# Attention and a mixture of experts: expert rows in units of 128 instead of blocks of 256

**Trace summary.** The page is one execution under the profiler, slowest core; times in us unless marked ns, Lnnn a source line. Parts: engine busy times, 40 slices in busy tenths (PEclk is TensorE's granted clock), DMA queues, the critical chain, the costliest instruction groups (busy, mean ns, idle before and its releaser), DMA issues.

```text
span 1138.9 us, 26307 instructions
## 1 busy us (share of the span) xinstructions
PE 999.7 (88%) x7659; PEld 730.9 (64%) x7660; DVE 723.6 (64%) x1862; ACT 578.4 (51%) x1289; POOL 367.4 (32%) x536
## 2 busy tenths in 40 slices
PE   5688889888898879798998998979998999898995
PEld 3233434444443437677777886868877888787884
DVE  5765777777786655555775765656555765665753
ACT  2135555555554664233535655555554664655652
POOL 5200121435426352073001433333333333333332
PEclk9779999999999999998999999999999999999998
DMA  5524325344432222177433434244243442433232
GB/s 156 137 70 105 89 61 133 92 108 132 125 94 77 80 80 86 47 244 267 147 112 122 120 49 123 40 121 121 47 108 61 116 126 38 122 56 103 47 49 29
DMA packets 105808, 114.98 MB, mean 101 GB/s; under 512 B 20092, under 2 KB 97864, under 8 KB 105552
## 3 DMA queue, kind: packets, MB, share of 16 engines
q1 hardware_dynamic: 85072, 66.08, 21.5%
q0 software_dynamic: 20064, 47.20, 17.1%
q10 hardware_dynamic: 560, 0.53, 0.1%
HBM read 73.64 MB, written 37.25 MB: 97 GB/s over the span
## 4 chain that ended last, share of the span: by engine, by line
PE 40%; issue 7%; DMA 4%; DVE 2%; ACTq 1%; ACT 1%; SPq 1%; POOL 1%; DVEq 0%; POOLq 0%
PE ff_psH L2171 24%; PE ff_psY L2182 14%; DMA ff_xrow<-expert_in 2%; PE ff_psX L2156 2%; DMA out_dram<-ff_ysc,ff_trow 1%; DMA ff_xrow<-xn 1%; ACTq L1952 1%; DVE ff_actl L2366 0%; DVE ff_actf L2373 0%; DVE ff_ysb L2437 0%; ACT ff_ysc L2282 0%; SPq L1952 0%; POOL out_dram L2140 0%; ACT ff_wx L2257 0%; DMA out_dram<-ff_x 0%
## 5 line engine op out<-in xcount | busy, mean ns | idle before, releaser
L2171 PE MATMUL ff_psH<-xh,ff_wx 128*128 128x256 f16 x1872 | 323.9, 278 | 27.6 <-issue 22.8
L2171 PE MATMUL ff_psH<-xl,ff_wx 128*128 128x256 f16 x936 | 259.9, 278 | 0.0
L1122 DVE TENSOR_REDUCE fast_negm<-fast_psS 128x2 f32<-128x512 f32 x256 | 169.5, 686 | 88.7 <-PE fast_psS L513 87.1
L2171 PEld LDWEIGHTS ff_psH<-xh,ff_wx 128*128 128x128 f16 x1872 | 186.3, 100 | 57.5 <-issue 25.2
L884 ACT ACTIVATE fast_PT<-fast_psT 128x512 f32<-128x512 f32 x256 | 145.8, 598 | 74.3 <-PE fast_psT L545 74.0
L2140 POOL DMA_INDIRECT out_dram<-ff_ysc,ff_trow x78 | 123.5, 1583 | 172.3 <-ACT ff_ysc L2282 145.4
L2373 DVE SCALAR_TENSOR_TENSOR ff_actf<-ff_psH,ff_b1a,ff_gel 128x256 f32<-128x256 f32 x234 | 112.5, 481 | 91.3 <-ACT ff_gel L2236 91.1
L2182 PE MATMUL ff_psY<-ff_wx,ff_acth 128*128 128x256 f16 x936 | 155.4, 273 | 0.0
L2236 ACT ACTIVATE ff_gel<-ff_psH,ff_b1g 128x256 f32<-128x256 f32 x234 | 109.5, 468 | 63.4 <-PE ff_psH L2171 52.6
L2231 ACT ACTIVATE ff_acth<-ff_actf 128x256 f16<-128x256 f32 x282 | 115.5, 410 | 27.5 <-DVE ff_actf L2373 25.2
L2182 PE MATMUL ff_psY<-ff_wx,ff_actl 128*128 128x256 f16 x468 | 127.6, 273 | 0.0
(11 more groups left out here) (260 smaller groups left out, 1618.2 us busy)
## 6 DMA issues: line engine op xcount, KB each, us to landing
ff_st<-in_L_ffn_We_dram POOLq DMA_DIRECT2D x12, 1536.0 KB, 7.2
ff_xrow<-expert_in SPq DMA_DIRECT2D x40, 256.0 KB
ff_st<-in_L_ffn_We_dram POOLq DMA_DIRECT2D x12, 768.0 KB, 8.6
fast_Qs<-qstk SPq DMA_DIRECT2D x48, 128.0 KB
fast_xbuf<-in_x_dram SPq DMA_DIRECT2D x8, 512.0 KB, 5.0
fast_words<-in_mask_BxSxS_bk_dram SPq DMA_DIRECT2D x8, 512.0 KB, 3.8
fast_xres<-in_x_dram SPq DMA_DIRECT2D x8, 512.0 KB, 4.1
out_dram<-fast_x1s SPq DMA_DIRECT2D x8, 512.0 KB, 5.1
```

The costliest lines, as they stand in the source:

```text
L1122: nc.vector.tensor_reduce(negm[:, two(b), t, 2 * p:2 * p + 2], src, AX.X, ALU.max, negate=True).then_inc(sem["max_done"], 1)
L2171: mm = nc.tensor.matmul(psH[j % stage.banks][:, half * NB:(half + 1) * NB], a[:, dt, lo:lo + P], x[:, dt, :], start=(dt == 0 and i == 0), ...
```

**Old kernel.**

| | before |
|---|---|
| time, median of 3 (lowest to highest) | 1140.84 us (1138.48 to 1143.28) |
| profiled execution: time / span | 1140.49 us / 1138.9 us |
| PE busy | 999.7 us, 88% |
| DVE busy | 723.6 us, 64% |
| ACT busy | 578.4 us, 51% |
| POOL busy | 367.4 us, 32% |
| granted TensorE clock, mean | 0.965 |
| chain that ended last: first / second product of blocks | 24% / 14% of the span |

**Computes.**

```python
x = x + attention(layernorm(x), ctx_1024, mask)     # x: 8 x 512 x 256, 16 heads
xf = layernorm(x).reshape(4096, 256)
ys = geglu(xf @ Ws1 + bs1) @ Ws2 + bs2              # shared part, width 512
top_val, top_idx = top_k((xf @ Wr + br) / 1.5, 2)   # two of E = 12 experts
top_w = softmax(top_val)
for e in range(12):                                 # width 768; geglu(a, g) = a * gelu(g)
    yE[e] = geglu(xf @ We1[e] + be1[e]) @ We2[e] + be2[e]
out = x + ys + sum_e yE[e] * w[:, e]                # w is zero for experts not chosen
```

**Change tried.** Experts are worked through in units of UN = 128 rows, two units in one loop iteration, the second under its own branch. The first product of a unit uses six PSUM banks (the four of before, the bank of the biases and the second one of the second product), one for each of the six pairs. High and low halves are made in four groups of pairs (2, 2, 1, 1). Weight pieces go beside every other pair, three in a unit, so over the first four units. A unit has one scatter; its scaled rows lie in one of two buffers, and GpSimd waits for the scatter of the unit before ahead of its own row numbers rather than behind each scatter. Tables, spare rows and zero rows are sized by 128; two lists of spare rows are made where there were six. The order of the terms of the first product is changed so that the low half of the rows comes last.

```diff
+UN = P
+NUNIT = (2 * N + E * (UN - 1)) // UN
-FEW = 4
+FEW = 8
+EACH = 3
+SPLITS = ((0, 1), (2, 3), (4,), (5,))
-SEEN = 4
-LISTS = [(0, 0), (0, 1), (1, 0), (1, 1), (1, 2), (1, 3)]
+SEEN = 2
+LISTS = [(0, 0), (0, 1)]
...
+    psE = psH + [psB, psY[1]]
...
+            def pair(t):
                 with eng.If(t < n):
...
+                    own(t, 0)
+                    with eng.If(t + 1 < n):
+                        own(t + 1, 1)
...
+                lead = PIECES // EACH
+                with eng.Fori(0, lead // 2) as p:
+                    def beside(k):
+                        def at_pair(j):
+                            if j % 2:
+                                piece(e + 1, half + (1 + u), 1 - u, at, p * (2 * EACH) + (k * EACH + j // 2), j == 1)
+                        return at_pair
...
+        def add_rows(e, u, k, n, beside):
...
-            nc.gpsimd.tensor_copy(taken[:], target[:])
-            nc.gpsimd.tensor_copy(trow[:], target[:]).then_inc(expert.sem["t_set"], 1)
+            nc.gpsimd.tensor_copy(taken[:], target[:]).then_inc(expert.sem["t_set"], 1)
             expert.until(pool, "t_set", of(expert, "t_set", n, 1), alone=True)
-            expert.until(pool, "w_set", of(expert, "w_set", n, 1), alone=True)
+            expert.until(pool, "added", of(expert, "added", n), alone=True)
+            nc.gpsimd.tensor_copy(trow[:], target[:]).then_inc(expert.sem["t_link"], 1)
+            expert.until(pool, "t_link", of(expert, "t_link", n, 3), alone=True)
             expert.until(pool, "y_scaled", of(expert, "y_scaled", n, 1), alone=True)
-            for j in range(NBT):
-                pool.indirect_dma_start(out=out_rows, out_offset=bass.IndirectOffsetOnAxis(ap=trow[:, j:j + 1], axis=0),
-                                        in_=ysc[:, j, :], in_offset=None, bounds_check=N - 1,
-                                        compute_op=ALU.add).then_inc(expert.sem["added"], 16)
-            expert.until(pool, "added", of(expert, "added", n, 16 * NBT), alone=True)
-            pool.sem_inc(expert.sem["row_done"], 1)
+            pool.indirect_dma_start(out=out_rows, out_offset=bass.IndirectOffsetOnAxis(ap=trow[:], axis=0), in_=ysc[:, k, :],
+                                    in_offset=None, bounds_check=N - 1, compute_op=ALU.add).then_inc(expert.sem["added"], 16)
...
+        def expert_unit(e, u, k, n, beside):            # TensorE
+            (wa, wb) = (w1[u], w2[u])
+            expert.until(pe, "xl", of(expert, "xl", n, 1))
+            for j in range(EX_PAIRS):
+                expert.until(pe, "act", of(expert, "act", n - 1, j + 1))
...
+                for half in range(2):
+                    lo = (half * EX_PAIRS + j) * P
+                    terms = [(a, dt, x) for x, a in ((xh, wa[0]), (xh, wa[1]), (xl, wa[0])) for dt in range(DT)]
+                    for i, (a, dt, x) in enumerate(terms):
+                        mm = nc.tensor.matmul(psE[j][:, half * UN:(half + 1) * UN], a[:, dt, lo:lo + P], x[:, dt, 0:UN],
+                                              start=(i == 0), stop=(i == len(terms) - 1))
+                mm.then_inc(expert.sem["h_mm"], 1)
+            row_transposes(expert, n + 1)
+            expert.until(pe, "y_ready", of(expert, "y_ready", n))
+            for s, these in enumerate(SPLITS):
+                expert.until(pe, "actl", of(expert, "actl", n, s + 1))
+                for j in these:
+                    for i, (a, x) in enumerate([(acth, wb[0]), (acth, wb[1]), (actl, wb[0])]):
+                        mm = nc.tensor.matmul(psY[0][:, 0:D], a[:, j, 0:UN], x[:, j, :], start=(j == 0 and i == 0),
+                                              stop=(j == EX_PAIRS - 1 and i == 2))
+            mm.then_inc(expert.sem["y_mm"], 1)
...
+        def expert_unit(e, u, k, n, beside):            # ScalarE
+            def high(s):
+                lo, hi = SPLITS[s][0], SPLITS[s][-1] + 1
+                expert.until(act, "act", of(expert, "act", n, hi))
+                if s == 0:
+                    expert.until(act, "y_mm", of(expert, "y_mm", n))
+                nc.scalar.activation(acth[:, lo:hi, 0:UN], products[:, lo // 2, lo % 2:lo % 2 + hi - lo, :], ACT.Copy)\
+                    .then_inc(expert.sem["acth"], 1)
+
+            for j in range(EX_PAIRS):
+                expert.until(act, "act", of(expert, "act", n, j - 1))
+                expert.until(act, "h_mm", of(expert, "h_mm", n, j + 1))
+                nc.scalar.activation(gel[:, j % 2, 0:UN], psE[j][:, UN:2 * UN], ACT.Gelu, bias=b1g[:, j:j + 1])\
+                    .then_inc(expert.sem["gelu"], 1)
+                if j in (2, 4, 5):
+                    high((2, 4, 5).index(j))
+                if beside:
+                    beside(j)
+            row_high(expert, n + 1)
+            high(3)
             expert.until(act, "y_ready", of(expert, "y_ready", n, 1))
             expert.until(act, "w_set", of(expert, "w_set", n, 1))
-            expert.until(act, "row_done", of(expert, "row_done", n))
...
+            expert.until(act, "added", of(expert, "added", n - k))
+            nc.scalar.activation(ysc[:, k, :], ysb[:], ACT.Copy, scale=wrow[:]).then_inc(expert.sem["y_scaled"], 1)
...
+        def expert_unit(e, u, k, n, beside):            # VectorE
+            def low(s):
+                lo, hi = SPLITS[s][0], SPLITS[s][-1] + 1
+                expert.until(dve, "acth", of(expert, "acth", n, s + 1))
+                if s == 0:
+                    expert.until(dve, "y_mm", of(expert, "y_mm", n))
+                nc.vector.tensor_tensor(actl[:, lo:hi, 0:UN], products[:, lo // 2, lo % 2:lo % 2 + hi - lo, :],
+                                        acth[:, lo:hi, 0:UN], ALU.subtract).then_inc(expert.sem["actl"], 1)
+
+            for j in range(EX_PAIRS):
+                if j % 2 == 0:
+                    expert.until(dve, "actl", of(expert, "actl", n - 1, len(SPLITS) if j == 4 else j // 2 + 1))
+                expert.until(dve, "gelu", of(expert, "gelu", n, j + 1))
+                nc.vector.scalar_tensor_tensor(products[:, j // 2, j % 2, :], psE[j][:, 0:UN], b1a[:, j:j + 1],
+                                               gel[:, j % 2, 0:UN], ALU.add, ALU.mult).then_inc(expert.sem["act"], 1)
+                if j in (2, 4):
+                    low((2, 4).index(j))
                 row_weights(n, j)
                 if beside:
                     beside(j)
...
+            low(2)
+            row_low(expert, n + 1)
+            low(3)
+            expert.until(dve, "y_mm", of(expert, "y_mm", n, 1))
+            expert.until(dve, "y_scaled", of(expert, "y_scaled", n))
+            nc.vector.tensor_tensor(ysb[:], psY[0][:, 0:D], b2[:, bass.ds(e, 1), :].rearrange("p o d -> p (o d)"),
+                                    ALU.add).then_inc(expert.sem["y_ready"], 1)
```

More of the change, by code:

```diff
@@ L1833, in __init__ @@
         else:
-            self.per.update(meta_loaded=16, w_link=1, w_set=1, t_link=2, t_set=1, y_scaled=1, added=16 * NBT, row_done=1)
-        self.ahead = {n: 0 if n == "added" else v for n, v in self.per.items()}
+            self.per.update(meta_loaded=16, w_link=1, w_set=1, t_link=3, t_set=1, y_scaled=1, added=16, acth=len(SPLITS), actl=len(SPLITS))
+        self.ahead = dict(self.per)
         self.passed = passed or ctx.enter_context(nc.semaphore(f"{name}_passed"))
@@ L1887, in feed_forward @@
     tokf = sb("tokf", [P, SEEN], FP32)
-    spare = sb("spare", [P, E, NBT], FP32)
+    spare = sb("spare", [P, E, 1], FP32)
     ratio = sb("ratio", [P, LEFT * QT], FP32)
@@ L1915, in feed_forward @@
     actl = sb("actl", [P, EX_PAIRS, NB], FP16)
[L1916 to L1924, removed]
+    products = sb("products", [P, 3, 2, UN], FP32)
+    ysb = sb("ysb", [P, D], FP32)
+    ysc = sb("ysc", [P, 2, D], FP32)
+    rowmeta = sb("rowmeta", [P, 1, DX - D], FP32)
+    eq = sb("eq", [P, 1], FP32)
+    taken = sb("taken", [P, 1], FP32)
+    target = sb("target", [P, 1], FP32)
+    filled = sb("filled", [P, 1], FP32)
+    wrow = sb("wrow", [P, 1], FP32)
+    trow = sb("trow", [P, 1], I32)
     e_now = sb("e_now", [P, 1], FP32)
@@ L1961, in one, with own @@
                 before(e, u, last)
-            def own(t, beside=None):
+            def own(t, k, beside=None):
+                body(e, u, k, nc.s_assert_within(at + t, 0, NUNIT - 1, skip_runtime_bounds_check_because=
+                                                 "t < n, and an expert's last unit is within all experts' units"), beside)
+            def pair(t):
                 with eng.If(t < n):
-                    body(e, u, nc.s_assert_within(at + t, 0, NBLK - 1, skip_runtime_bounds_check_because=
-                                               "t < n, and an expert's last block is within all experts' blocks"), beside)
+                    own(t, 0)
+                    with eng.If(t + 1 < n):
+                        own(t + 1, 1)
@@ new lines, in one, with alone_ @@
+                with eng.Fori(0, lead // 2) as p:
[4 more added lines that the diff above has]
```

(133 more changed lines are left out.)

92 lines of the change are left out of this document (34 added, 58 removed).

**Forecast.** TensorE was taken to set the pace where the experts run: 1141 - 45 (padding) + 29 (waits beside weight pieces) - 2 (lists, scatter) = 1123 us, taken as 1127 us for longer expert switches; range 1100 to 1160 us.

**Outcome.** Run time went up by 5.7%.

The changed kernel took 1207.42 us (median of 9 runs, 1201.51 to 1208.82) against 1141.9 us for the kernel before (10 runs): ratio 1.0568, 95% interval 1.055 to 1.0586. It is slower by 65 us. The profiled execution took 1206.28 us, with a span of 1204.7 us.

What follows compares the result with a forecast made beforehand.

Steps and rivals of the forecast that it cites:

- A unit costs half a block, 6.2 us: TensorE's expert work: 128 rows take 6.2 us against 12.23 us for a block of 256, so nothing is gained per row.
- about 45 us less: Padding removed in the expert work: 70 or 71 units where 78 half blocks ran, 7 to 8 times 6.2 us.
- A VectorE product of 128 columns costs about 350 ns: VectorE's instructions: a fixed part stays, so 481 ns for 256 columns falls to about 350, not 240.
- TensorE waits 0.6 to 0.7 us behind the last first product, 29 us in all: 44 units with weight pieces: about 2 us of second product must cover the chain behind the last first product.
- one delay at the end of the chain: Second product of units with weight pieces: the forecast TensorE wait of 0.6 to 0.7 us a unit.
- Some 4 us go to longer expert switches: Change from one expert to the next: the summed 1123 us was raised to 1127 us for longer switches.
- The shorter start and the one scatter at the end give 2 us: Outside the expert units: fewer spare-row lists and one scatter at the end save some 2 us.
- The way to the other side that I named: Short instructions and scatter hold every unit to 7.1 us; 71 units take 504 us, end about 1166 us; slower 0.28.

**Why the prediction was wrong.**

The prediction was 1127 us, 1.3% faster; the kernel took 1207.42 us, 5.7% slower. Point by point:

- A unit costs half a block, 6.2 us, and 70 or 71 units replace 78 half blocks, about 45 us less: right, and a little high. A first-product matmul of 128 columns took 56 ns, and there are 70 units. A unit at full pace takes about 6.24 us, 0.13 us more than half a block, so what is spent at full pace fell by 39.8 us.
- A VectorE product of 128 columns costs about 350 ns: right, 348 ns.
- In the 44 units with weight pieces (the next expert's weights, split into halves by ScalarE and VectorE beside the unit) TensorE waits 0.6 to 0.7 us behind the last first product, 29 us in all: this is the step that failed. The mechanism is the one that acted, but its size was wrong by two to three times. Over the 41 such units that are not an expert's last the extra was 79.9 us, 1.95 us a unit: 70 us of waits for low halves inside the second product, and 10 us behind it. With the pieces' work left out 19.2 us of it remained, so the pieces' own part is some 60 us, about twice the 29, and the whole kernel took 1149.12 us, 58.3 us less. **This is the main cause of the outcome.** With blocks of 256 rows the same pieces lay beside 3.93 us of second product and cost nothing (0.0 us over 20 blocks); beside 2.00 us they set the pace. I had charged one delay at the end of the chain. In a unit of the trace the matmuls of its second product start late three times: by about 0.7 us for the low half of pairs 2 and 3, by 0.9 us for that of pair 4, behind a piece for which VectorE waits for ScalarE, and by 0.2 us for that of pair 5, behind the next rows' halves. With the third piece issued behind the last halves, the same work otherwise, the kernel took 1168.65 us, 38.8 us less; with that done on VectorE alone 1177.2 us, 30.2 us less. So two thirds of what the pieces cost, 38.8 of 58.3 us, lay in their order and not in the amount of work.
- Some 4 us go to longer expert switches: far too small, and for want of a mechanism. The extra at the 11 switches rose from 20.8 to 49.0 us, +28.2. The pieces account for little of it: with the third piece moved 47.5 us remained, with all the pieces' work left out 44.0 us. Behind a unit TensorE's sequencer has branches and table loads to run. It may run them while issued matmuls are still being worked off, and the last wait for a low half decides when it may begin: in one switch 2.1 us ahead of the matmuls' end before, 0.5 us after. Over the 11 switches this head start shrank from 21.9 to 5.8 us, 16 of the 28 us. Another 4 us are waits inside the second product of the last units. The work itself, from the sequencer's first instruction behind the unit to the next matmul, grew from 40.9 to 49.7 us; one branch ahead of the last expert is 3.6 us of that, 3.9 us where it had taken 0.33. The lost head start shows also at the jump back behind every second unit, 0.4 us where blocks had none. With the pieces left out and the last two groups of the second product waiting for nothing, the kernel took 1129.93 us, 19.2 us less than with the pieces alone left out. On the room for such a head start, the Trainium skill ("Advanced Engine Details and Errata", Engine Queue Depths) gives TensorE a queue of 64 entries. The trace does not contradict it: the 2.1 us of head start are about 19 matmuls of 109 ns, with as many loads 38 entries.
- The shorter start and the one scatter at the end give 2 us: right in direction for the end, 3.9 us less behind the last matmul. The 1.8 us ahead of the experts are not shown to come from the change: in the profiles of the five kernels with units of 128, which are alike up to there, the experts began anywhere from 603.4 to 608.9 us, and before at 608.0.
- The way to the other side that I named had every unit at 7.1 us and the end at 1166 us, with the chain or the scatter as the reason. The scatter held no unit up: all 69 idle spells ahead of ScalarE's scaling of a result ended with VectorE's sum of the second product. Units without pieces stayed at 6.25 to 7.1 us, those with pieces went to about 8.2.

In one sum: -39.8 at full pace, +79.9 in second products of units with pieces and behind them, +28.2 at the switches, +4.0 in and behind other units, -0.8 in first products, -5.7 outside: +65.8 us, which is the difference of the spans.

With the pieces' work and the late waits gone, the switches still showed 33.5 us of extra against 20.8 before. Of the 12.7 us between them 5.2 are a shorter head start (16.7 us in sum against 21.9, as the last wait there still stands only 12 matmuls ahead of the end), and 7.2 are a longer way from the sequencer's first instruction to the next matmul (48.1 us against 40.9). Open is why that way is longer, and why the one branch ahead of the last expert took 3.5 to 3.9 us in every kernel with units of 128.

**What to carry to other kernels.**

Halving a unit halves the time that covers the chain behind its last product, but not the chain: fixed parts and side work stay, so count from the last matmul to the last operand, with everything that stands ahead of it in the engines' order, before betting on less padding. Side work that waits for another engine belongs behind the last operand that the bottleneck waits for; here that order alone was worth 38.8 us. And look where a loop body's last wait falls on the bottleneck engine: branches behind it are free only as long as matmuls released by it last.

**What the runs showed of the hardware that was not expected.**

Loads of 128x128 weights hid entirely behind matmuls of 128 columns: 72 pairs in 4.03 us, 56 ns each. The Trainium skill ("TensorE: Matmul & The Clock Gate", Back-to-back issue gap) gives about 81 ns for a stream of such pairs; this trace differs: an estimate by that figure, 72 times 81 ns, is 5.8 us for a first product.

A switch also costs by the clock. Windows of the kernel after (the figure behind POOL is the granted clock): ahead of an idle spell of 5.01 us and behind it.

```profile
906.00:911.40 5.40, 5.34 (x72) 4.44 (x69) 3.63 (x14) 3.48 (x12) 2.35 (x5) 1.00 0.34 51
916.36:919.00 2.64, 2.64 (x26) 2.64 (x27) 0.38 (x2) 0.21 (x1) 1.04 (x3) 0.50 0.29 67
```

The granted clock was 1.00 (2.4 GHz) ahead of the idle spell and 0.50 (1.2 GHz) behind it. The kernel before shows the same (0.53 from 877.73 to 880.50 us, behind 3.33 us). With the longer switches it happened more often: from the first expert matmul to the last the clock stood at 1.2 GHz for 20.5 us before and 43.4 us after. Counting the matmuls that started in those stretches at what they cost at full pace, some 10 us were lost to it before and 18 after, an estimate. The extra in an expert's opening first product is alike in both (16.2 and 17.0 us) all the same, because before other waits stood there too (3.1 us in one expert's opening first product with the clock at 2.4 GHz throughout). So of the 65 us some 8 may go to the clock, as a consequence of the longer idle spells; no run tested that alone.
